# Self-attentions with spread preparing steps, three ring banks and a batch closed beside the next one

**Profile.** The page is one execution under the profiler, slowest core; times in us unless marked ns, Lnnn a source line. Parts: engine busy times, 40 slices in busy tenths (PEclk is TensorE's granted clock), DMA queues, the critical chain, the costliest instruction groups (busy, mean ns, idle before and its releaser), DMA issues. The chain is left out here.

```text
span 11926.0 us, 122632 instructions
## 1 busy us (share of the span) xinstructions
PE 8896.8 (75%) x42562; PEld 4791.4 (40%) x42674; DVE 6153.4 (52%) x11582; ACT 4500.6 (38%) x7841; POOL 1872.9 (16%) x1912
## 2 busy tenths in 40 slices
PE   4777564976888889889878778877886887555555
PEld 1222233642322256456534334443443333344444
DVE  6777331015656556346339668845335554444443
ACT  3666121112444546236227446622112443233332
POOL 1000002021101011011001101100001000555555
PEclk8888556976899889999978889888777998777777
DMA  3221221212112100000000000000002221455455
GB/s 66 45 37 21 45 41 70 71 49 37 30 27 36 22 12 2 8 12 2 8 12 1 1 1 1 1 9 5 0 0 48 47 39 36 141 159 151 147 160 151
DMA packets 243488, 521.43 MB, mean 44 GB/s; under 512 B 55051, under 2 KB 94837, under 8 KB 241431
## 3 DMA queue, kind: packets, MB, share of 16 engines
q1 hardware_dynamic: 154887, 232.49, 9.9%
q0 software_dynamic: 88064, 282.15, 8.0%
HBM read 425.31 MB, written 75.53 MB: 42 GB/s over the span
## 5 line engine op out<-in xcount | busy, mean ns | idle before, releaser
L695 ACT ACTIVATE probs<-scores 128x1024 f32<-128x1024 f32 (+4 forms) x1024 | 927.0, 941 | 1230.3 <-PE scores L606 945.0
L776 DVE TENSOR_REDUCE row_max<-ring 128x1 f32<-128x512 f32 (+3 forms) x1792 | 1048.7, 629 | 354.7 <-PE ring L580 280.2
L2922 PE MATMUL r_psum_y<-r_diagonal,r_got 128*128 128x128 f32 x4096 | 689.6, 341 | 604.3 <-ACT r_diagonal L2969 310.8
L2826 POOL DMA_INDIRECT r_got<-in_L_ffn_tables,r_pick_now x960 | 937.7, 977 | 554.4 <-issue 267.5
L606 PE MATMUL scores<-query_stack,key_stack 99*128 99x512 bf16 (+3 forms) x2816 | 843.7, 392 | 161.9 <-DVE levels L798 79.5
L2922 PEld LDWEIGHTS r_psum_y<-r_diagonal,r_got 128*128 128x128 f32 x4096 | 657.7, 253 | 686.0 <-ACT r_diagonal L2969 356.0
L626 PE MATMUL outputs<-probs,head_values 128*32 128x512 f32 (+3 forms) x5632 | 766.9, 619 | 105.4 <-ACT probs L692 103.6
L580 PE MATMUL ring<-key_stack,query_stack 96*128 96x512 bf16 (+3 forms) x1792 | 651.2, 393 | 148.2 <-DVE row_max L776 57.7
L692 ACT ACTIVATE probs<-levels,quant 128x1024 f32<-128x1024 uint8 x512 | 613.4, 1233 | 291.9 <-DVE levels L798 290.5
L798 DVE TENSOR_SCALAR levels<-scores 128x1024 uint8<-128x1024 f32 x512 | 608.7, 1220 | 163.6 <-PE scores L606 133.3
L2747 DVE TENSOR_TENSOR_SCAN state<-decay,added 128x1024 f32<-128x1024 f32 x256 | 583.7, 2280 | 33.6 <-ACT decay L2721 33.1
(11 more groups left out here) (536 smaller groups left out, 15802.2 us busy)
## 6 DMA issues: line engine op xcount, KB each, us to landing
joined_heads<-heads_out SPq DMA_DIRECT2D x512, 32.0 KB, 2.0
expert_w<-in_L_ffn_w SPq DMA_DIRECT2D x16, 1024.0 KB, 10.3
r_got<-in_L_ffn_tables,r_pick_now POOLq DMA_INDIRECT x960
quant_parts<-parts SPq DMA_DIRECT2D x48, 256.0 KB, 5.2
query_stack<-quant_parts SPq DMA_DIRECT2D x48, 256.0 KB, 8.6
key_stack<-quant_parts SPq DMA_DIRECT2D x48, 256.0 KB, 8.4
query_stack<-cross_parts SPq DMA_DIRECT2D x48, 256.0 KB, 8.3
normed_parts<-parts SPq DMA_DIRECT2D x48, 256.0 KB, 5.1
```

The costliest lines, as they stand in the source:

```text
L695: nc.scalar.activation(dst, s_ps[0:k_rows, 2 * (e % 2):2 * (e % 2) + 2, off:GROUP], ACT.Exp, scale=scale).then_inc(probs_ready, 1)
L776: nc.vector.reduce_max(row_max[:, i, qt, at:at + 1], src[:, 0:cols], AX.X).then_inc(ring_read, 1)
L2826: nc.gpsimd.indirect_dma_start(out=b["got"][:, n, :], out_offset=None, in_=b["tables"], in_offset=bass.IndirectOffsetOnAxis(ap=b[picks][:, ...
L2922: last = nc.tensor.matmul(y_ps[:, c, t * P:(t + 1) * P], row, b["diagonal"][:, k % 2, n, :], start=False, stop=(k == RHEADS * per - 1 and ...
```

**Timings so far.**

| what | us |
|---|---|
| median of three runs | 11899.67 (11892.79 to 11907.55) |
| profiled execution, time | 11927.84 |
| profiled execution, span | 11926.0 |
| PE busy | 8896.8 (75%) |
| DVE busy | 6153.4 (52%) |
| ACT busy | 4500.6 (38%) |
| L776 DVE row maxima, 1792 of them | 1048.7 |
| L798 DVE levels, 512 of them | 608.7 |

**Task.**

```python
# quantised (layer 0)
q, k, v = fake_quant(x) @ Wqkv.T + b          # weights fake-quantised
p = softmax(fake_quant(q @ k.T * scale, s_attn, zp_attn))
x = layernorm(x + fake_quant(p @ v) @ Wproj.T + bproj)
# normed (layer 1)
q, k, v = norm_head(x @ Wq + bq), norm_head(x @ Wk + bk), norm_head(x @ Wv + bv)
x = layernorm(x + softmax(q @ k.T / 4) @ v @ Wo + bo)
# causal (layer 3): a context of 77 rows stands ahead of the tokens
x = layernorm(x + softmax(mask(q @ [k_ctx, k].T / 4)) @ [v_ctx, v] @ Wout + bout)
```

**Patch.**

- `own_order` replaces `main_order` for the three self-attentions: it has three places in each slot, and `staggered` puts the preparing steps some places apart instead of one after another; the maxima are shared out by their estimated VectorE cost.
- In the normed and the causal layer the ring has three banks and the outputs one; the quantised layer keeps two and two.
- The closing of a batch (output projection, residual, mean, variance, root, spread) becomes ring steps, `finishing`, that stand in the first slots of the next batch's list. Only the last batch still ends with `add_norm`. The first batch now has a list of its own, the loop runs batches 1 and 2, and the fourth list stands behind it.
- The batch is staged once, in four pieces, and not twice. In the closing steps the sum is written into the residual itself.

```diff
+    stage_pieces = 1 if cross else HALVES * FC
+    ring_banks, out_banks = (3, 1) if maxed and own else (2, HALVES)
+    def staggered(at, m, nx):
+        where = [(at + piece // 2, ("stage", m, nx, piece)) for piece in range(0 if m else stage_pieces)]
...
+            return where + list(zip((at + k for k in (2, 4, 5, 6, 8, 9, 11, 13)), steps)) + [(at + 12 + t, ("stack", m, nx, t)) for t in range(sides)]
...
+    def finishing():
+        place = {"sums": 1, "den_wide": 4, "normal": 11 if quantised else 7, "scaled": 12 if quantised else 7}
+        where = [(at, (kind, -1, HALVES - 1)) for kind, at in place.items()]
+        outs = (17, 20, 29, 32) if quantised else (14, 17, 20, 23)
+        where += [(outs[FC * j + c], ("out", j, c)) for j in range(HALVES) for c in range(FC)]
+        if quantised:
+            where += [(23, ("out_mean", 0)), (35, ("out_mean", 1))]
+        squares, var, root = ((26, 38), (30, 42), (46, 52, 55, 57)) if quantised else ((19, 25), (22, 28), (31, 35, 37, 39))
+        where += [(squares[j], ("out_squares", j)) for j in range(HALVES)] + [(var[j], ("out_var", j)) for j in range(HALVES)]
+        return where + list(zip(root, (("out_root",), ("out_inverse",), ("out_spread", 0), ("out_spread", 1))))
...
+        for n in range(len(slots) + 6):
+            live = n < len(slots)
+            order += [("scores", n, 0)] if live else []
+            order += plan.get(3 * n, [])
+            order += [("scores", n, 1)] if live else []
+            order += plan.get(3 * n + 1, [])
+            order += [("values", n - 1)] if 0 < n <= len(slots) else []
+            order += plan.get(3 * n + 2, [])
...
-                        if r >= 2:
-                            pe.wait_ge(ring_read, r - 1)
-                        return r_ps[:, r % 2, :]
+                        if r >= ring_banks:
+                            pe.wait_ge(ring_read, r - ring_banks + 1)
+                        return r_ps[:, r % ring_banks, :]
...
-                            if first and g:
-                                pe.wait_ge(raw_ready, HALVES * (g - 1) + half + 1)
+                            if first and HALVES * g + half >= out_banks:
+                                pe.wait_ge(raw_ready, HALVES * g + half - out_banks + 1)
...
+                        elif kind == "out":
+                            _, j, c = step_
+                            out = ring_bank(step_)
+                            if j == HALVES - 1 and c == 0:
+                                pe.wait_ge(heads_joined[0], 16 * PACK)
+                            for k in range(FC):
+                                last = nc.tensor.matmul(out, wo[:, k, c * P:(c + 1) * P], joined[:, k, j * GROUP:(j + 1) * GROUP], start=(k == 0), stop=(k == FC - 1))
+                            last.then_inc(ring_ready, 1)
...
-        with nc.Fori(0, BATCH - 1) as b:
-            batch(main_order(True), b, b + 1)
-        batch(main_order(False), BATCH - 1, None)
+        else:
+            batch(own_order(True, False), 0, 1, closes=False)
+            with nc.Fori(1, BATCH - 1) as b:
+                batch(own_order(True, True), b, b + 1, b - 1, closes=False)
+            batch(own_order(False, True), BATCH - 1, None, BATCH - 2)
```

More of the change, by code:

```diff
@@ L319, in first_pass @@
         return out
-    ring_kinds = ("project", "vproj", "vars", "spread", "max", "turn", "sums", "normal")
+    ring_kinds = ("project", "vproj", "vars", "spread", "max", "turn", "sums", "normal", "out", "out_mean", "out_var", "out_spread")
+    stage_pieces = 1 if cross else HALVES * FC
+    ring_banks, out_banks = (3, 1) if maxed and own else (2, HALVES)
     per_group = len(slots) // HGS
     def prepare(m, nx):
-        out = [("stage", m, nx)] + ([("contexts", m, nx)] if context else [])
+        out = [("stage", m, nx, piece) for piece in range(stage_pieces if cross or not m else 0)] + ([("contexts", m, nx)] if context else [])
         for t in range(sides):
             out += [("project", m, nx, t, j) for j in range(HALVES)]
-            out += [("squares", m, nx, t)] if normed else [("split", m, nx, t)]
+            out += [("squares", m, nx, t)] if normed else [("split", m, nx, t)] + ([] if cross else [("stack", m, nx, t)])
         out += [("vproj", m, nx, j) for j in range(HALVES)] if own else []
@@ L336, in prepare @@
             for t in range(sides):
-                out += [("spread", m, nx, t, j) for j in range(HALVES)] + [("split", m, nx, t)]
+                out += [("spread", m, nx, t, j) for j in range(HALVES)] + [("split", m, nx, t), ("stack", m, nx, t)]
             out.append(("vaffine", m, nx))
@@ L342, in maxima @@
         return [("max", g, nx) + job for job in jobs]
+    def staggered(at, m, nx):
+        where = [(at + piece // 2, ("stage", m, nx, piece)) for piece in range(0 if m else stage_pieces)]
+        if context:
+            where.append((at, ("contexts", m, nx)))
+        if not normed:
+            steps = [("project", m, nx, 0, 0), ("project", m, nx, 0, 1), ("split", m, nx, 0), ("project", m, nx, 1, 0), ("project", m, nx, 1, 1),
+                     ("split", m, nx, 1), ("vproj", m, nx, 0), ("vproj", m, nx, 1)]
+            return where + list(zip((at + k for k in (2, 4, 5, 6, 8, 9, 11, 13)), steps)) + [(at + 12 + t, ("stack", m, nx, t)) for t in range(sides)]
+        steps = [("project", m, nx, 0, 0), ("project", m, nx, 0, 1), ("project", m, nx, 1, 0), ("squares", m, nx, 0), ("project", m, nx, 1, 1),
+                 ("vproj", m, nx, 0), ("squares", m, nx, 1), ("vars", m, nx, 0), ("vproj", m, nx, 1), ("vars", m, nx, 1), ("vsquares", m, nx),
+                 ("vsum", m, nx), ("roots", m, nx), ("inverse", m, nx), ("wide", m, nx), ("spread", m, nx, 0, 0), ("spread", m, nx, 0, 1),
+                 ("split", m, nx, 0), ("spread", m, nx, 1, 0), ("spread", m, nx, 1, 1), ("split", m, nx, 1), ("vaffine", m, nx)]
+        return where + list(zip((at + k for k in (2, 3, 4, 5, 5, 6, 7, 7, 8, 9, 9, 11, 12, 14, 16, 17, 18, 18, 19, 20, 20, 20)), steps)) + [(at + 20 + t, ("stack", m, nx, t)) for t in range(sides)]
@@ new lines, in split_attention, with own_order, put @@
+    dve_cost = {"project": 0.75, "vproj": 0.7, "vars": 0.25, "vsum": 1.2, "inverse": 2.7, "spread": 1.45, "sums": 0.2, "scaled": 0.7,
+                "out": 0.75, "out_mean": 1.4, "out_var": 0.2, "out_inverse": 0.2, "out_spread": 1.4}
+    def own_order(has_next, finish):
+        places = 3 * per_group
+        plan = {}
+        def put(n, place, step_):
+            plan.setdefault(3 * n + place, []).append(step_)
+        if finish:
+            for place, step_ in finishing():
+                put(0, place, step_)
+        for place, step_ in staggered(1, 1, 0) + (staggered(3 * (HGS // 2 * per_group) + 1, 0, 1) if has_next else []):
+            put(0, place, step_)
+        for (g, half), n in last_slot.items():
+            put(n + 1, 2, ("raw", g, half))
+            if has_next and n == len(slots) - 1:
+                break
+            put(n + 2, 2, ("sums", g, half))
+            put(n + 3, 1, ("den_wide", g, half))
+            put(n + 4, 2 if quantised else 1, ("normal", g, half))
+            put(n + 5 if quantised else n + 4, 0 if quantised else 1, ("scaled", g, half))
+        for g in range(HGS):
+            target, nx = (g + 1) % HGS, (g + 1) // HGS
+            jobs = first_pass(target) if maxed and (not nx or has_next) else []
+            if not jobs:
+                continue
+            cost = lambda job: 0.2 + (PACK * CTX if job[1] is None else min(GROUP, (job[0] + 1) * P - job[2] * GROUP) if causal else GROUP) / 960
+            last = places - 9
+            base = places * g
+            other = [sum(dve_cost.get(step_[0], 0) for step_ in plan.get(base + q, [])) for q in range(last)]
+            total, done = sum(other) + sum(cost(job) for job in jobs), 0.0
+            for q in range(last):
+                done += other[q]
+                while jobs and (q == last - 1 or done + cost(jobs[0]) / 2 <= total * (q + 1) / last):
+                    done += cost(jobs[0])
+                    plan.setdefault(base + q, []).append(("max", target, nx) + jobs.pop(0))
+            plan.setdefault(base + last, []).append(("turn", target, nx))
+        if quantised:
+            for steps in plan.values():
+                steps.sort(key=lambda step_: {"scaled": 0, "normal": 2}.get(step_[0], 1))
+        order = []
+        for n in range(len(slots) + 6):
[6 more added lines that the diff above has]
+            order += plan.get(3 * n + 2, [])
+        return order
@@ L397, in split_attention @@
         joined = sb("joined_heads", [P, FC, SEQ])
+        out_sq = sb("out_squares", [P, HALVES, FC, GROUP]) if own else None
         probs = sb("probs", [P, 2, 2, 2, GROUP])
@@ L469, in split_attention, with attend @@
             context_stacks(chip, mode, params, key_bias, joined, parts, context_parts, keys_c, values_c)
-        def attend(order, b, b_next, s_ps, r_ps, o_ps):
```

(114 more changed lines are left out.)

12 lines of the change are left out of this document (7 added, 5 removed).

**Outcome.** Faster: a run takes 3.1% less time than it did.

The changed kernel takes 11529.94 us in the median of four runs (11523.64 to 11537.21), the kernel before, beside it, 11903.15 us. The ratio is 0.9688, 95% interval 0.9671 to 0.9705: 373 us less, where 250 us were forecast.

A forecast was written before the change was run, and what follows sets the result against it. Inside a batch the three self-attentions were taken as limited by TensorE and what it hands over, between batches by a serial tail. Terms of 135, 72, 30 and 15 us sum to 252 us: 11,650 us, range 11,490 to 11,800.

The forecast's parts named there:

- the third ring bank: Normed and causal layers: acts on the maxima that weight loads wait for; about 72 us normed, 30 us causal.
- taking TensorE's idle time as all that there is to win: Normed layer: TensorE idle 21.6 us in 170 us; half taken as gain, about 18 us a batch, or 72 us.
- The closing beside the next batch: Three of four batch boundaries in each self-attention: serial tail runs beside the next attention; 63 + 36 + 36 = 135 us.
- idle time in TensorE hides work: Quantised layer, 25.5 idle us in 118: half of the tail's 18.8 us hidden; in the others most lengthens busy stretches.
- the loop's end: Quantised layer, between batches: 5.8 us of issue that stays, so about 21 us a boundary is gained.
- The order and staging once: Three self-attentions: spreading the preparing steps and staging once a batch instead of twice; 15 us in all.
- The single output bank should cost little: Normed and causal layers: little cost, since the copy that frees the bank is queued directly behind the last values product.
- The closing steps might stop the in-order queues: Normed and causal layers: a step waiting for a transfer stops all, some 25 us a batch; 11,960 us; slower 0.06.

**Why the prediction was right, and where a step was wrong.**

The forecast was 11,650 us with a range of 11,490 to 11,800; 11,530 us came out, inside the range, with a gain of 373 us where the sum had 252 us. The direction and the two causes were right. Their sizes were not.

**The main cause is the third ring bank, and its term was the one sized most wrongly.** The ring is the set of PSUM banks that the row maxima and the other side steps share. The prediction had 102 us for its third bank (72 us in the normed and 30 us in the causal layer), half of TensorE's idle time in the normed layer and a smaller part in the causal one. With three ring banks and one output bank put alone into the kernel before, it took 0.9843 of the time before, about 187 us less; in the profile the normed layer fell from 1273.8 to 1181.0 us and the causal one from 951.4 to 866.1 us, 178 us together. With the single output bank and two ring banks the ratio was 0.9997 (0.9986 to 1.0007), so the gain is the ring's. Taking the third bank out of the changed kernel lost some 240 us: with the closing inside the lists, which uses the same ring, the bank is worth still more.

The step that failed is taking TensorE's idle time as all that there is to win. In the normed layer TensorE was idle 1273.0 - 1072.8 = 200 us before and 1181.0 - 999.4 = 182 us with the banks alone: of the 92 us only 19 came out of idle time, and 73 out of time that the profile calls busy, with the same products at the same granted clock of 0.90. That the 72 us forecast here came near is therefore luck. In the causal layer, where the 30 us rested on no row of its waits, 33 us came out of idle and 52 us out of busy time, at a granted clock of 0.93 both times. A maxima product that stands alone is shown with 0.38 us, and two in a row with 0.60 to 0.61 us together; so each break in the row makes the following product look about 0.16 us longer. In the normed layer 302 of the 960 maxima products began when the product ahead of them had ended, and with the banks alone 43. The maxima products themselves account for 36 of the 73 us; the rest is spread over other products and was not taken apart. The waits of the maxima's weight loads on VectorE fell from 527 to 303 in that layer, and from 327.6 to 203.3 us.

The Trainium skill, in Perfetto Trace Analysis, section Identifying the Most-Contended Engine, says that matmul busy share "is not a good measure of how close you are to roofline" because matmuls are pipelined. This trace agrees, with 1072.8 us busy falling to 999.4 us for the same work. The Trainium skill, in Perfetto Trace Analysis, section Matmuls, says that independent groups should rotate through different PSUM banks so that the reading of one overlaps the products of the next. Here a third bank was worth 187 us and a second output bank nothing.

**The closing beside the next batch: 135 us forecast, about 149 us measured, but the layers came out in reverse.** With the closing (a batch's output projection, residual and layer norm) put back behind each list of steps, the kernel took 0.9813 of the time before, against 0.9688. In the profiles that is 43, 77 and 47 us in the quantised, normed and causal layers over three boundaries, or 14, 26 and 16 us a boundary, where 21, 12 and 12 us were forecast; that the sums lie close is luck. The reasoning was that idle time in TensorE hides work: 25.5 us in 118 us of the quantised layer, little in the other two. It hardly did. In the last batch the moved steps, less what staging the batch once saves, lengthened the quantised list from 222.5 to 239.5 us, though TensorE was idle for 49 us of it, and only 4 us of that were filled. The normed list, with 20 us idle, went from 232.1 to 233.6 us; 8 us were filled, and TensorE's busy time grew by 9.9 us, at a granted clock of 0.95 and not 0.93. The causal list went from 171.8 to 184.9 us. What the forecast left out is that the moved steps need the ring: with two ring banks, and not three, the same steps lengthened the normed list by 11.1 us. The quantised layer has two ring banks in all these kernels; it was not run with three. Another reason is not excluded there: in its second list exponentials waited 69.5 us for levels without the closing and 87.9 us with it, so the chain from TensorE to VectorE to ScalarE may set the pace. This was not tried alone. And the loop's end, which the forecast left standing at all three boundaries (5.8 us each), stays only where the loop goes round, with 5.4 us; at the other two 1.9 and 1.6 us are left.

**The order and staging once: 15 us forecast; small by itself, as forecast.** With only the new order the ratio was 0.9979 (0.9968 to 0.9990). Staging once was not run apart from the closing. In the profiles the order gave 8 us in the quantised and 7 us in the normed layer, and the causal layer became 26 us slower, 977.3 against 951.4 us; with three banks the new order costs it 22 us too, 888.1 against 866.1 us. TensorE's busy time there grew by 23 and 24 us, at a granted clock of 0.91 and not 0.93. The kernel before with a single output bank was 17 us slower in this layer too, at 0.91, though its whole time was the same, so a part of this may be spread from one execution to another. The cause is open.

**The single output bank should cost little: it cost nothing (0.9997). The closing steps might stop the in-order queues, to 11,960 us: they did not;** the list that grew most paid 17 us in its last batch for a gap of 36 us. That 11,960 us does not follow from its own term either: 25 us a batch in two layers over three boundaries is 150 us, less than the 252 us that it was to eat.

By parts, measured one upon the other from the kernel before: order 0.2%, banks 1.7%, closing 1.25%, which make the 3.1%. The last two lean on each other: with two ring banks the closing is worth 0.9%, and the banks after it 2.0%.

**What to carry to other kernels.**

Where one engine fills PSUM banks that another empties, and both also do other work in order, try one bank more early, and look for a second bank elsewhere that nobody waits for. Don't take an engine's idle time as the limit of what a removed wait can give where its busy time counts products that stand alone as longer. Don't take an engine's idle time as a measure of how much moved work it hides either: look first at what the moved steps share with the steps around them, here the ring.

**What was not expected of the hardware.**

The same 960 maxima products showed 365.9 us of busy time with two ring banks and 329.8 us with three, at one granted clock of 0.90. The closing, which kept TensorE busy for 19.5 us at a granted clock of 0.70 behind the second normed list, added 8.5 us of busy time inside it, at 0.95. And the stretch between the normed and the causal layer, which the kernels here hardly changed, took between 4931 and 4965 us in seven profiles.
